# A residual addition and a copy moved into the next round of a four-layer block, with new orders of its steps

**Profiler page.** The page is one execution under the profiler, slowest core; times in us unless marked ns, Lnnn a source line. Parts: engine busy times, 40 slices in busy tenths (PEclk is TensorE's granted clock), DMA queues, the critical chain, the costliest instruction groups (busy, mean ns, idle before and its releaser), DMA issues.

```text
span 1743.7 us, 25260 instructions
## 1 busy us (share of the span) xinstructions
PE 1507.3 (86%) x8707; PEld 1069.4 (61%) x8756; DVE 1106.2 (63%) x2182; ACT 668.7 (38%) x927; POOL 551.5 (32%) x697
## 2 busy tenths in 40 slices
PE   4788898888988469999987898989989898998887
PEld 2333433333433158888866676868778786877666
DVE  3787786778776945555665866575755656574432
ACT  1266666566666312322234232323333342332211
POOL 5345543535632013423221421322322222232130
PEclk8699998999999869999989999999999999999997
DMA  5222222312212030110100101000010101001000
GB/s 144 49 54 63 61 56 51 68 41 64 57 42 47 8 117 25 37 49 25 44 13 25 25 1 37 1 20 17 0 36 0 36 0 36 0 0 25 1 13 12
DMA packets 56285, 60.99 MB, mean 35 GB/s; under 512 B 15637, under 2 KB 41509, under 8 KB 56221
## 3 DMA queue, kind: packets, MB, share of 16 engines
q1 hardware_dynamic: 42525, 43.85, 9.7%
q0 software_dynamic: 13408, 16.29, 4.4%
q10 hardware_dynamic: 288, 0.00, 0.0%
HBM read 25.48 MB, written 8.90 MB: 20 GB/s over the span
## 4 chain that ended last, share of the span: by engine, by line
PE 47%; issue 24%; DVE 13%; POOL 8%; ACT 5%; DMA 1%; POOLq 0%; DVEq 0%; SPq 0%; ACTq 0%
PE ps L1727 11%; PE ps L1755 8%; PE ps L810 6%; PE ps L783 4%; PE ps L797 3%; PE ps L744 3%; POOL h L1355 3%; PE ps L1738 3%; DVE mc L497 3%; POOL kT L1333 3%; PE ps L752 2%; PE ps L1713 2%; ACT pT0a L671 1%; PE ps L1767 1%; DVE race L601 1%
## 5 line engine op out<-in xcount | busy, mean ns | idle before, releaser
L497 DVE TENSOR_REDUCE mc<-ps 128x2 f32<-128x1024 f32 x256 | 306.3, 1220 | 48.1 <-PE ps L783 47.9
L1755 PE MATMUL ps<-w_hi,h 128*128 128x256 f32 x1024 | 223.3, 301 | 0.6 <-DVE h L1576 0.6
L250 POOL DMA_DIRECT2D k_st<-k_hi x256 | 123.8, 489 | 269.1 <-PE ps L797 253.8
L1636 ACT ACTIVATE h<-ps 128x512 fp32r<-128x512 f32 x128 | 76.5, 598 | 323.8 <-PE ps L1788 186.4
L1727 PE MATMUL ps<-xT_b,w_hi 128*128 128x512 f32 x512 | 173.0, 419 | 5.7 <-ACT maskT L1630 5.7
L1755 PEld LDWEIGHTS ps<-w_hi,h 128*128 128x128 f32 x1024 | 167.6, 190 | 6.1 <-DVE h L1576 4.2
L783 PE MATMUL ps<-k_st,q_st 48*128 48x512 f32 x512 | 139.1, 540 | 36.0 <-DVE mc L497 36.0
L1576 DVE SCALAR_TENSOR_TENSOR h<-ps,h 128x512 fp32r<-128x512 f32 x128 | 88.4, 691 | 117.8 <-ACT h L1636 116.3
L783 PEld LDWEIGHTS ps<-k_st,q_st 48*128 48x128 f32 x512 | 52.6, 202 | 169.3 <-DVE mc L497 83.0
L1355 POOL TENSOR_TENSOR h<-hf,h 128x512 fp32r<-128x512 f32 x64 | 82.8, 1293 | 222.6 <-DVE h L1587 222.6
L1755 PE MATMUL ps<-w_lo,h 128*128 128x256 f32 x512 | 143.6, 280 | 0.0
(11 more groups left out here) (260 smaller groups left out, 3433.5 us busy)
## 6 DMA issues: line engine op xcount, KB each, us to landing
q_st<-q_hi SPq DMA_DIRECT2D x256, 32.0 KB, 2.0
k_st<-k_hi POOLq DMA_DIRECT2D x256, 32.0 KB, 2.0
q_st<-q_lo SPq DMA_DIRECT2D x128, 32.0 KB, 2.1
k_st<-k_lo POOLq DMA_DIRECT2D x128, 32.0 KB, 2.0
x<-in_x_dram SPq DMA_DIRECT2D x8, 512.0 KB, 3.8
x_dram<-x SPq DMA_DIRECT2D x8, 512.0 KB, 2.9
yn<-x_dram SPq DMA_DIRECT2D x16, 256.0 KB, 4.4
x<-x_dram SPq DMA_DIRECT2D x16, 256.0 KB, 3.9
```

The source lines that it names most:

```text
L250: eng.dma_start((q_st, k_st)[which][par][64 * e + DH * r:64 * e + DH * r + DH, j, :].bitcast(F32), src[(2 * j + e) * DH:(2 * j + e + 1) * ...
L497: v.tensor_reduce(mc[par][:, qt, 2 * HU + j:MC:NPAIR], ps[:, at:at + 2, :], AX_X, ALU.max).then_inc(max_done, 1)
L1636: a.activation(h[s][m % 2][0][:, :], ps[:, RING[s] + m % 2, :], ACT.Relu).then_inc(F[s]["relu"], 1)
L1755: last = t_.matmul(ps[:, ACC[s] + t // 2, (t % 2) * D:(t % 2 + 1) * D], h[s][m % 2][a][:, t * P:(t + 1) * P], ws[k][:, m, :], start=m == 0 ...
```

**Timings so far.**

| | us |
|---|---|
| median of 3 runs | 1740.57 |
| lowest, highest | 1738.17, 1748.87 |
| the profiled execution's own time | 1745.47 |
| its span | 1743.7 |
| busy: TensorE (PE) | 1507.3 (86%) |
| busy: VectorE (DVE) | 1106.2 (63%) |
| busy: ScalarE (ACT) | 668.7 (38%) |
| busy: GpSimd (POOL) | 551.5 (32%) |

**Computes.**

```python
x = x + attn_a(layernorm(x))   # attention in which a top-k picks 307 of 512 queries of each head
x = x + ffn(layernorm(x))      # 256 -> 1024 -> 256, 4 of 16 blocks of 64 hidden units by a router
x = x + attn_b(layernorm(x))   # below
x = x + ffn(layernorm(x))      # the same feed-forward weights again
```

```python
# attn_b: x is [4096 tokens, 256]; the recurrence runs over the 8 sequences, not over the tokens
a = rmsnorm(x) * scale1
q, k, v = a @ wq.T, a @ wk.T, a @ wv.T
alpha = sigmoid((silu(a @ wg1.T + bg1) @ wg2.T + bg2) / 16)
S = alpha * S + k v^T;  o = q S          # per head of 16
out = layernorm_per_head(o) * silu(a @ wog.T + bog) @ wo.T
y = x + out
y = y + (silu(n @ w_gate.T) * (n @ w_up.T)) @ w_down.T     # n = rmsnorm(y) * scale2
```

**Change tried.** The addition "o.x" goes from the end of a round to the start of the next (it becomes part of the product stream; in MERGED it stands behind g.u0), and the copy "z.y" from behind g.T to behind g.u1. The memsets of VectorE's "init" are cut in two, and stand behind the first masking and behind the first transposes' share. The three lists and OPEN, the start of the block rounds, are new as a whole. No instruction is added or dropped.

```diff
 W_STREAM = ["g.T", "g.m0", "g.u0", *(f"g.{k}{m - (k == 'd')}" for m in range(1, 8) for k in "mud"), "g.d7", "g.end",
             "f1.ln", "f1.T", "f1.rt", "f1.lg", *hidden(1)]
+W_STREAM.insert(W_STREAM.index("g.u1") + 1, "o.x")
...
-BEFORE = [(name, 0) for name in ["init", *chain(0)]]
+BEFORE = [(name, 0) for name in chain(0)]
+BEFORE.insert(1, ("init0", 0))
+BEFORE.insert(3, ("init1", 0))
...
-MERGED = ["g.T", "z.y", "rec7", "g.m0", "g.u0", "g.m1", "g.u1", "o.mean", "g.d0", "o.ln", "g.m2", "g.u2",
-        "g.d1", "g.m3", "g.u3", "o.T", "z.ln", "g.d2", "g.m4", "o.wo", "z.rms", "g.u4", "g.d3", "g.m5", "z.T", "g.u5",
-        "g.d4", "z.o0", "g.m6", "g.u6", "g.d5", "g.m7", "z.o1", "g.u7", "z.o2", "z.o3", "g.d6", "g.d7", "z.o4",
-        "g.end", "f1.ln", "z.o5", "z.o6", "z.o7", "f1.T", "og", "f1.rt", "f1.lg", "z.o8", "f1.m0c", "f1.mk", "rec0",
-        "f1.m0", "rec1", "f1.m1", "f1.d0", "rec2", "f1.m2", "f1.d1", "rec3", "f1.m3", "rec4", "f1.d2", "f1.m4",
-        "f1.d3", "rec5", "f1.m5", "rec6", "f1.d4", "f1.m6", "o.rms", "f1.d5", "f1.m7", "f1.d6", "f1.d7", "f1.end",
-        "o.x"]
+MERGED = ["g.T", "rec7", "g.m0", "g.u0", "o.x", "g.m1", "g.u1", "o.mean", "z.y", "g.d0", "g.m2", "o.ln",
+        "g.u2", "g.d1", "g.m3", "o.T", "g.u3", "z.ln", "g.d2", "g.m4", "o.wo", "z.rms", "g.u4", "g.d3", "g.m5", "z.T",
+        "g.u5", "g.d4", "g.m6", "g.u6", "z.o0", "g.d5", "g.m7", "g.u7", "z.o1", "z.o2", "z.o3", "g.d6", "g.d7",
+        "z.o4", "z.o5", "g.end", "z.o6", "z.o7", "f1.ln", "z.o8", "f1.T", "og", "f1.rt", "f1.lg", "f1.m0c", "f1.mk",
+        "rec0", "f1.m0", "rec1", "f1.m1", "f1.d0", "rec2", "f1.m2", "f1.d1", "rec3", "f1.m3", "f1.d2", "rec4",
+        "f1.m4", "rec5", "f1.d3", "f1.m5", "rec6", "f1.d4", "f1.m6", "o.rms", "f1.d5", "f1.m7", "f1.d6", "f1.d7",
+        "f1.end"]
...
-        def init(i):
-            for s in range(2):
-                link(v.memset(maskT[s][:, :], 0.0))
-                for n in range(3):
-                    v.memset(maskT[s][QUAD * (n + 1):QUAD * (n + 1) + 1, :], 1.0)
-                last = v.memset(lg[s][:, :, 0:TOPK], BIG)
-            link(last)
-            v.memset(const["tiny"][:, 0:1], 0.0).then_inc(x_out, 32)
+        def init(s):
+            link(v.memset(maskT[s][:, :], 0.0))
+            for n in range(3):
+                v.memset(maskT[s][QUAD * (n + 1):QUAD * (n + 1) + 1, :], 1.0)
+            link(v.memset(lg[s][:, :, 0:TOPK], BIG))
+            if s == 1:
+                v.memset(const["tiny"][:, 0:1], 0.0).then_inc(x_out, 32)
```

More of the change, by code:

```diff
@@ L995 @@
         BEFORE += [(f"wt{k}", 0) for k in LATE_IN.get(_name, {}).get(_n, ())]
-OPEN = ["p1.mask", "f0.m0c", "z.ready", "f0.mk", "f0.m0", "p1.T", "f0.m1", "f0.d0", "f0.m2", "p1.wo", "p1.x",
[14 rows of a table removed]
+OPEN = ["f0.m0c", "p1.mask", "f0.mk", "z.ready", "f0.m0", "p1.T", "f0.m1", "f0.d0", "f0.m2", "p1.wo", "p1.x",
[14 rows of a table added]
 def opened(name):
@@ L1026 @@
 BEFORE += [opened(name) for name in OPEN]
-MERGED = ["g.T", "z.y", "rec7", "g.m0", "g.u0", "g.m1", "g.u1", "o.mean", "g.d0", "o.ln", "g.m2", "g.u2",
[5 rows of a table removed]
-        "o.x"]
-FINAL = ["g.T", "z.y", "rec7", "g.m0", "g.u0", "g.m1", "g.u1", "g.d0", "g.m2", "g.u2", "g.d1", "g.m3", "g.u3",
[4 rows of a table removed]
+MERGED = ["g.T", "rec7", "g.m0", "g.u0", "o.x", "g.m1", "g.u1", "o.mean", "z.y", "g.d0", "g.m2", "o.ln",
[6 rows of a table added]
+FINAL = ["g.T", "rec7", "g.m0", "g.u0", "g.m1", "o.x", "g.u1", "g.d0", "g.m2", "z.y", "g.u2", "g.d1", "g.m3",
[4 rows of a table added]
 Z_NEXT = Z_START[1:] + steps("z.o", NOUT) + ["og"] + steps("rec", T8)[:CUT]
-Z_HERE = ["z.y"] + steps("rec", T8)[CUT:] + ["o.mean", "o.ln", "o.T", "o.wo", "o.rms", "o.x"]
+Z_HERE = ["z.y"] + steps("rec", T8)[CUT:] + ["o.mean", "o.ln", "o.T", "o.wo", "o.rms"]
 assert sorted(MERGED) == sorted(W_STREAM + Z_NEXT + Z_HERE) and sorted(FINAL) == sorted(W_STREAM + Z_HERE)
@@ L1587, in gated @@
             v.tensor_copy(h[1][m % 2][0][:, :], buf).then_inc(G["hh"], 1)
-        parts = {"init": init, "z.ready": z_ready, "z.ln": z_ln, "z.rms": z_rms, "z.T": lambda i: low(z_turn(i, 0), 0, s1),
+        parts = {"z.ready": z_ready, "z.ln": z_ln, "z.rms": z_rms, "z.T": lambda i: low(z_turn(i, 0), 0, s1),
                  f"z.o{GATE_AT}": gate_in, "og": og_out, "o.ln": o_ln, "o.T": lambda i: low(z_turn(i, 1), 0),
@@ L1593, in dve @@
         for s in range(2):
+            parts[f"init{s}"] = lambda i, s=s: init(s)
             parts[f"p{s}.mask"] = lambda k, s=s: masked(k, s)
```

**After the run.** The kernel now needs 3.1% less time.

The changed kernel took 1685.74 us in the median of 4 runs (1682.62 to 1689.05), against 1739.37 us (1734.83 to 1748.87) for the kernel before beside it: 53.6 us less. The ratio is 0.9685, with a 95% interval of 0.9639 to 0.9731, which is 47 to 63 us. The profiled execution took 1682.62 us, with a span of 1680.9 us.

A forecast was written before the change was run, and what follows sets the result against it. TensorE was taken to bound the second half, held up by the order of work at round boundaries. From 1740.6 us, minus 44 (moves), minus 4 (start), plus 1 (new waits) gave 1693.6; forecast 1693 us, range 1682 to 1711.

The forecast's parts named there:

- ScalarE's stream holds TensorE at the round's boundary: At six round boundaries: ScalarE's copy ahead of the first silu waits for addition and store; TensorE idles 34.3 us in total.
- The term of 44 us: At six round boundaries: the moves remove 34.3 us of TensorE idle time and 6 x 1.6 us of slow clock.
- Both operations are moved: At round starts: addition (2.3 us) and copy (1.1 us) both go behind the first two gate products and run under products.
- The start, 4 us: Once, at 608.8 us: 4.7 us of memsets, put behind the masking, fit into VectorE's waits nearly whole, saving 4 us.
- The searched orders move nothing: In the newly searched orders: apart from the moves and memsets, nothing that could be costed changes; taken as zero.
- Small new waits, 1 us: No place named: 1 us taken off the gain for small new waits.
- The strongest way to the other side: In GpSimd's and ScalarE's hidden-product streams: addition and copy delay the low part or next silu, moving the 6 us wait; near 1744 us.

**Why the prediction was right on the time, and which step of it failed.**

The prediction gave 1693 us (1682 to 1711), and the kernel took 1685.74 us. The main cause was read rightly. The term for the start was too small, one of the two moves was not needed, and the step on the searched orders failed: it had them move nothing, and in the loop they cost 8 us, in other stretches they won some.

*ScalarE's stream holds TensorE at the round's boundary.* This was the prediction's main step, and it is shown. The copy of the normalised input was ahead of the first silu in ScalarE's order and waited for the residual addition, which waited for the output's store. TensorE stood for 5.7 us on average, six times. With only the copy moved behind the second gate product, the kernel took 1700.2 us against 1741.9 us; with both operations moved and nothing else, 1696.7 us; with everything but the two moves, 1729.6 us. The main cause of the 53.6 us is therefore the copy's place, some 42 to 45 us of it.

*The term of 44 us: 34.3 us of idle time and 6 x 1.6 us of half rate.* The sum is right for the moves: alone, they shorten the six rounds by 43.3 us, with TensorE at full clock throughout the loop. In the loop they take 5.0 us of idle time and 2.1 us of busy time from each round (100.9 us with 92.5 busy before, 93.7 us with 90.4 busy after), against 5.7 and 1.6 us in the prediction, whose 1.6 us was read from one round's 3.8 us at a granted clock of 0.58. At half rate three products of 512 columns take 427 ns each (1178.69 to 1179.97 us in the kernel before), at full rate 233 ns (1135.47 to 1136.17 us in the change). The Trainium skill, in "TensorE: Matmul & The Clock Gate", section "Wait — 56ns, not 53.3ns?", states start-to-start times of 426.7 ns at half rate and 215.7 ns at full rate for 512 columns. The trace agrees at half rate; at full rate it has 233 ns, and this number decides here.

*Both operations are moved.* The term counts on both, and one was enough. The addition's own move is worth nothing that these runs show: 1700.2 us without it and 1696.7 us with it, intervals overlapping, and six rounds of 547.9 and 548.3 us. It waits for the store either way, on an engine that is idle at that time.

*The start, 4 us.* Mis-sized. VectorE's memsets stood ahead of the masking that TensorE waited for, and the place was right. But with the memsets moved alone the kernel was 9.4 us faster (5 to 14 us), and the stretch in the trace 7.2 us shorter: 5.0 us of idle time, and 2.2 us because fewer products ran at half rate (granted clock 0.80 instead of 0.75). The prediction counted the clock at the boundaries and left it out here.

*The searched orders move nothing.* This is the step that failed; only its sum came near. Without the first attention (its code is the same in all kernels, and single traces differ in it by up to 13 us), the trace of the change takes 1083.8 us; that of the two moves alone takes 1091.3 us, and less the 7.7 us that the new start took from its stretch it would be 1083.6 us. Within that sum, the five rounds of the loop take 8.5 us more with the new order (477.0 against 468.5 us: 2.0 us less idle time, 10.5 us more busy time), and the opening, ahead of the loop, and the groups ahead of it win 8 us (382.8 against 391.0 us), some 3 us of them by the clock alone, as said below. The loop's loss is one step. The last gate projection (three products of 512 columns) had stood where TensorE waits for the router's mask; the new list puts it earlier. TensorE then waits 1.35 us instead of 0.65 us for the mask, the clock falls to half behind it for 3.4 us, and each round takes 95.4 us; with only this projection put back, the clock stays at 1.00, and a round takes 93.8 us. Its idle time is 2.9 us in both, so that the loss is all clock. So of the 44 us only 34.8 us appear in the change's own rounds, and a reader of its trace alone would think that the clock had not come back.

*Small new waits, 1 us.* Too small by a little. In five rounds of the change TensorE waits 3.5 us more for the mask (6.8 against 3.3 us), 4.8 us less for the normalised tokens (1.1 against 5.9 us), and 3.4 us for the normalised outputs of the heads, for which it did not wait before: 2.1 us more together. With the moves alone, a later silu holds it 0.8 us in each round of the loop, 4.0 us in five; this is the idle time that the moves did not win, and the clock gave back nearly as much more than the prediction had counted.

*The strongest way to the other side* (addition and copy hold up the next products where they now stand, near 1744 us) did not occur: in the change's trace the copy waits 0.8 us for the addition, under products, and no wait of TensorE for it is left.

Not settled: the opening took 189.5 us in the change's trace, and 192.4 us in three other kernels with the same opening order. The traces show that it is the clock: TensorE has the same waits, but in the two stretches that differ it is busy 51.9 us in the change and 54.7 to 54.9 us in the others. The round after the loop has the same difference (79.8 against 82.0 and 82.4 us) between kernels that share its order. Why the clock stayed low for longer there is open, and with one trace of each, chance is not ruled out. For this reason the order with the projection put back is shown to be faster in the loop, but not as a whole kernel: its one execution took 1682.8 us, as long as the change's fastest.

**What to carry to other kernels.**

On an in-order engine, look at what stands ahead of the operation that the busiest engine waits for: a cheap copy of 1 us had a wait of 6.5 us in front of it, and moving it by a few steps gave 42 us. A long wait on an engine with nothing else to do there (15 us on GpSimd) can stay, as long as it ends before that engine is next needed (here by 0.4 us). When an order is changed as a whole, compare stretch by stretch between the same events, for a loss of 8 us in the loop was hidden by gains elsewhere. And count idle time by what follows it as well as by its sum: here the same 2.9 us per round, laid out in another way, cost 1.6 us of half rate in every round.

**What had not been expected of the hardware.**

- The clock fell in every round of the change behind a stretch whose longest idle time was 1.35 us, among small products and transposes. It did not fall where the same place had 0.65 us and three products of 512 columns more; which of the two kept it up is not separated. Granted clock in three stretches there, of 3 us each; the change:
```profile
1193.00:1196.00 3.00, 1.65 (x12) 1.10 (x10) 2.26 (x20) 0.14 (x1) 0.45 (x1) 1.00 0.00 0
1196.00:1199.00 3.00, 2.49 (x10) 2.20 (x11) 2.00 (x5) 1.05 (x2) 0.93 (x2) 0.63 0.00 0
1199.00:1202.00 3.00, 3.00 (x18) 2.36 (x17) 1.21 (x4) 0.60 (x1) 0.80 (x1) 0.80 0.00 0
```
The time at half rate, worked out from the last two lines: 2 x 0.37 x 3 + 2 x 0.20 x 3 = 3.4 us.
- With the same order and the same waits, TensorE was busy 51.9 us in one trace and 54.7 to 54.9 us in three others, at granted clocks of 0.95 and 1.00 against 0.91 and 0.94.
- The table load of ScalarE took 1.28 us at the boundary, and the silu started 0.02 us behind it (1175.30 to 1176.58, then 1176.60 us). The Trainium skill, "ScalarE: Activation LUTs", section "What ACT_TABLE_LOAD costs", states about 1.28 us for the load, and a drain of about 1.38 us with it. The trace agrees on the load, and shows no drain between copy, load and silu; the measured rows decide.
- The first attention, the same code in all kernels, took 597 to 610 us in eight traces.
